# A gate bias as a two-row product instead of a 128-row one

**Profiler page.** The page is one execution under the profiler, slowest core; times in us unless marked ns, Lnnn a source line. Parts: engine busy times, 40 slices in busy tenths (PEclk is TensorE's granted clock), DMA queues, the critical chain, the costliest instruction groups (busy, mean ns, idle before and its releaser), DMA issues.

```text
span 932.8 us, 22960 instructions
## 1 busy us (share of the span) xinstructions
PE 845.2 (91%) x7263; PEld 699.5 (75%) x7264; DVE 626.3 (67%) x1427; ACT 490.1 (53%) x1429; POOL 496.3 (53%) x1040
## 2 busy tenths in 40 slices
PE   4699999999999999999999999999759999999994
PEld 3477777777776777776777776777449999999994
DVE  4677777777777787877777777777524545554552
ACT  4356556666556665566666566665434434343431
POOL 2345555545555446555455555455335666666662
PEclk9789999999999999999999999999959999999998
DMA  6001111000111000111010110010001111111110
GB/s 210 24 24 30 30 34 52 28 28 28 28 45 41 28 28 28 28 51 34 28 28 28 28 57 28 28 28 7 13 23 30 35 39 39 35 38 39 39 39 17
DMA packets 29497, 33.86 MB, mean 36 GB/s; under 512 B 5440, under 2 KB 26882, under 8 KB 29474
## 3 DMA queue, kind: packets, MB, share of 16 engines
q1 hardware_dynamic: 25250, 25.01, 8.9%
q0 software_dynamic: 4224, 8.56, 3.0%
HBM read 25.14 MB, written 8.55 MB: 36 GB/s over the span
## 4 chain that ended last, share of the span: by engine, by line
PE 70%; DVE 12%; issue 7%; ACT 5%; POOL 4%; DMA 1%; SPq 1%; POOLq 0%; ACTq 0%; DVEq 0%
PE bank L1075 43%; PE bank L1082 9%; DVE vbd L914 4%; PE bank L1221 4%; PE bank L1205 4%; POOL kself L448 3%; PE bank L1269 2%; DVE mx L843 2%; ACT probs2T L561 2%; DVE bank L845 2%; PE bank L1202 2%; DVE x1lo L895 1%; PE bank L1142 1%; PE bank L1059 1%; PE bank L1124 1%
## 5 line engine op out<-in xcount | busy, mean ns | idle before, releaser
L393 POOL TENSOR_TENSOR v<-ss,eps 128x1 f32<-128x1 f32 x129 | 24.2, 187 | 246.9 <-ACT junk L566 241.1
L843 DVE TENSOR_REDUCE mx<-bank 128x8 f32<-128x512 f32 x128 | 87.8, 686 | 28.6 <-PE bank L1269 21.4
L845 DVE TENSOR_TENSOR bank<-bank,mx 128x512 f32<-128x512 f32 x128 | 89.5, 700 | 4.4
L1082 PE MATMUL bank<-cst,probs 128*128 128x128 f32 x512 | 82.0, 284 | 8.3 <-ACT probs L630 5.7
L1075 PE MATMUL bank<-mlp_hi,dense_hi 128*128 x264 | 87.5, 334 | 1.3 <-DVE dense_lo L1019 1.1
L1075 PE MATMUL bank<-qkv_hi,x1hi 128*128 128x512 f32 x192 | 86.8, 452 | 0.0
L1075 PE MATMUL bank<-mlp_lo,dense_hi 128*128 x264 | 84.1, 321 | 0.0
L387 POOL TENSOR_TENSOR tick<-nhalf 1x1 f32<-1x1 f32 x261 | 48.0, 184 | 65.0 <-DVE probs L1025 42.2
L395 POOL TENSOR_TENSOR rstd<-v,nhalf 128x1 f32<-128x1 f32 x129 | 72.2, 560 | 10.1
L1075 PE MATMUL bank<-qkv_lo,x1hi 128*128 128x512 f32 x192 | 77.5, 404 | 0.0
L1082 PEld LDWEIGHTS bank<-cst,probs 128*128 128x128 f32 x512 | 58.0, 143 | 25.8 <-issue 11.9
(11 more groups left out here) (220 smaller groups left out, 2504.0 us busy)
## 6 DMA issues: line engine op xcount, KB each, us to landing
xcT<-in_xcT SPq DMA_DIRECT2D x32, 192.0 KB, 2.4
mlp_raw<-in_mlp_w SPq DMA_DIRECT2D x32, 134.0 KB, 2.4
xin<-in_x SPq DMA_DIRECT2D x32, 128.0 KB, 2.1
h_rows<-h SPq DMA_DIRECT2D x32, 128.0 KB, 2.1
cin<-in_ctx SPq DMA_DIRECT2D x32, 64.0 KB, 2.5
mlp_lo<-in_qkv_w SPq DMA_DIRECT2D x2, 768.0 KB, 7.5
mlp_lo<-in_l_w SPq DMA_DIRECT2D x1, 640.0 KB, 4.6
kself<-h_rows,gi POOLq DMA_INDIRECT x33, 2.9
```

The lines of the kernel that those rows point to most:

```text
L843: ve.tensor_reduce(ms, s3, AX.X, ALU.max).then_inc(m_done[h], 1)
L845: ve.tensor_tensor(s3, s3, ms.unsqueeze(2).to_broadcast([P, HH, SEQ]), ALU.subtract).then_inc(done[h], 1)
L1082: last = te.transpose(dst[:, t * P:(t + 1) * P], src[:, t * P:(t + 1) * P], ident)
```

**Old kernel.**

| what | before |
|---|---|
| time, median of 3 | 934.64 us |
| the profiled execution's own time | 934.68 us |
| its span | 932.8 us |
| TensorE products busy | 845.2 us (91%) |
| TensorE weight loads busy | 699.5 us (75%) |
| VectorE, ScalarE, GpSimd busy | 626.3, 490.1, 496.3 us |
| chain that ended last: TensorE | 70% |
| mean granted clock of TensorE | 0.972 |

**Reference program.**

```python
memory_proj = einsum('bme,de->bmd', memory, W_mem)
attn = softmax(einsum('bnd,bmd->bnm', hidden_states, memory_proj) / sqrt(D))
memory_context = einsum('bnm,bmd->bnd', attn, memory_proj)
gate_input = concatenate([hidden_states, memory_context], axis=-1)
gate = sigmoid(einsum('bnf,df->bnd', gate_input, W_gate) + b_gate)
fused = hidden_states + gate * memory_context
return _rmsnorm(fused, norm_w)
```

**Patch.** The ones and the bias become tensors of 2 partitions, and the bias product contracts over 2 rows instead of 128. The copy that filled the other rows with zeros is gone, and so is the wait behind it; the two remaining copies come ahead of ScalarE's wait for GpSimd's set-up, and the semaphore that counts them ends at 3 instead of 4.

```diff
@@ -81,7 +81,7 @@
         cst = sb("cst", CONST_COLS)
         ident = cst[:, CONST["ident"]]
         before = cst[:, CONST["before"]]
-        bias_w, ones_w = sb("bias_w", D, F32R), sb("ones_w", P, F32R)
+        bias2, ones2 = sb("bias2", D, F32R, 2), sb("ones2", P, F32R, 2)
         normw_bc = sb("normw_bc", D)
         wpost_bc = sb("wpost_bc", D)
         w_in = sb("w_in", KT)
@@ -318,8 +318,8 @@
                 sp.dma_start(dst, a[name]).then_inc(s_cw, 16)
             sp.dma_start(dense_raw, a["dense_w"]).then_inc(s_cw, 16)
             sp.dma_start(slot_token, a["empty_slots"]).then_inc(s_cw, 16)
-            sp.wait_ge(bias_split, 4)
-            sp.dma_start(bias_w[1:2, :].bitcast(F32), bias_lo.bitcast(F32)).then_inc(s_l0, 16)
+            sp.wait_ge(bias_split, 3)
+            sp.dma_start(bias2[1:2, :].bitcast(F32), bias_lo.bitcast(F32)).then_inc(s_l0, 16)
             sp.dma_start(token_i[:, :], a["token_ids"]).then_inc(s_cw, 16)
 
             def store(j, p):
@@ -537,11 +537,9 @@
             act.wait_ge(s_pe_set, 1)
             sc.activation(gw_hi[:, D:2 * D], B[2][:, 0:D], ACT.Copy).then_inc(s_hi, 1)
             act.wait_ge(s_vec, 80)
+            sc.activation(bias2[0:1, :], bias_raw, ACT.Copy).then_inc(bias_split, 1)
+            sc.activation(ones2[:, :], nhalf[0:2, :].to_broadcast([2, P]), ACT.Copy, scale=-2.0).then_inc(bias_split, 1)
             act.wait_ge(s_init, 28)
-            sc.activation(bias_w[:, :], hid[:, 0:D], ACT.Copy).then_inc(bias_split, 1)
-            act.wait_ge(bias_split, 1)
-            sc.activation(bias_w[0:1, :], bias_raw, ACT.Copy).then_inc(bias_split, 1)
-            sc.activation(ones_w[:, :], nhalf[:, :].to_broadcast([P, P]), ACT.Copy, scale=-2.0).then_inc(bias_split, 1)
 
             def split_qkv(k):
                 def step(j, p):
@@ -773,8 +771,8 @@
             ve.scalar_tensor_tensor(gw_lo[:, 0:D], wmT, 0.5, gw_hi[:, 0:D].bitcast(F32), ALU.mult, ALU.subtract)
             ve.tensor_tensor(gw_lo[:, D:2 * D], B[2][:, 0:D], gw_hi[:, D:2 * D].bitcast(F32), ALU.subtract).then_inc(s_read, 1)
             dve.wait_ge(s_vec, 80)
-            dve.wait_ge(bias_split, 2)
-            ve.tensor_tensor(bias_lo, bias_raw, bias_w[0:1, :].bitcast(F32), ALU.subtract).then_inc(bias_split, 1)
+            dve.wait_ge(bias_split, 1)
+            ve.tensor_tensor(bias_lo, bias_raw, bias2[0:1, :].bitcast(F32), ALU.subtract).then_inc(bias_split, 1)
             dve.wait_ge(s_init, 28)
 
             def split_qkv(k):
@@ -1114,8 +1112,8 @@
                        lambda: pe.wait_ge(xlo_done, j + 1), end=False)
                 if once(j):
                     pe.wait_ge(s_l0, 48)
-                    pe.wait_ge(bias_split, 4)
-                te.matmul(B[2][:, D:2 * D], ones_w[:, :], bias_w[:, :], start=False, stop=False, skip_group_check=True)
+                    pe.wait_ge(bias_split, 3)
+                te.matmul(B[2][:, D:2 * D], ones2[:, :], bias2[:, :], start=False, stop=False, skip_group_check=True)
 
             def scores0(j, p):
                 pe.wait_ge(xW_copied, j + 1)
```

**Estimate beforehand.** TensorE was taken to bound the kernel where the change acts. To 934.6 us it added about 3 us kept from a 2 to 8 us shape-change loss and took off 0.2 us for the set-up: about 937.4 us, range 934.0 to 941.5 us.

**Outcome.** Slower: a run takes 1.1% more time than it did.

The changed kernel takes 945.12 us, the median of 5 runs (943.94 to 945.50), against 934.68 us for the kernel before (5 runs, 933.27 to 935.94). The ratio is 1.0108 with a 95% interval of 1.0095 to 1.0122: slower by 10.4 us.

What follows compares the result with a forecast made beforehand.

Steps and rivals of the forecast that it cites:

- The direction: Whole kernel: slower, 937.4 us against 934.6 us; chance of slower by over 0.2% 0.57, within 0.2% 0.34.
- fewer rows make the product no shorter: Bias product on TensorE: 256 columns still stream past, so its 0.12 us place in each of 32 turns stays.
- The forecast's other side: Bias product: loading 2 weight rows shortens its place by up to 0.06 us, 2 us over 32 turns; faster by over 0.2%: 0.09.
- the shape costs at both sides: Around the two-row product: the array's shape changes going in and coming back to the 128*128 transposes, losing time each way.
- The term that was mis-sized: Shape change around the bias product: 0.03 to 0.12 us a side, 0.06 to 0.24 us a turn, 2 to 8 us.
- a part would be given back: TensorE's waits for GpSimd's keys (12.3 us) and VectorE's low part (6.2 us) shorten, leaving about 3 us of loss.
- The set-up: Before the turns: ScalarE drops a 0.4 us copy; at most 0.2 us comes off the path.

**Why the prediction was wrong.**

The direction was right and the size was not. The forecast was 937.4 us with a range of 934.0 to 941.5 us; the kernel took 945.12 us.

**The main cause.** The bias product of two rows uses a part of TensorE's array with fewer rows than its neighbours, which use all 128, and the change from one shape to the other and back costs 0.32 to 0.33 us in each of 32 turns. With nothing but the rows of the product changed, 64 rows gave 945.28 us and a stretch of 0.83 us around the product (from the last two gate products of x to the first one of the context), 65 rows gave 934.22 us and 0.50 us; the full product has 0.51 us. 32 times 0.32 us is 10.2 us, and the median grew by 10.4 us. That the two agree so well is partly luck. In the profiled executions the span grew by 9.9 us: 0.7 us ahead of the first bias product, 9.6 us in the 29 turns from the third one on, 0.33 us each, and about 0.1 us behind the last, while the two turns between the first bias product and the third grew shorter by 0.5 us although both paid the price too. There TensorE was granted its lower clock from 25 to 35 us before and not in the changed kernel; the clock as the cause of those 0.5 us fits the rows, and no run isolates it.

The Trainium skill, TensorEngine Tiling (Array Packing), section Tiling Modes, lists shapes of 128, 64 and 32 rows and says that "Changing tiling mode (not just tile) drains the TensorE". The step between 64 and 65 rows agrees with that list, and two two-row products in a row, which paid once, agree with the rule; how large the price is, the 0.32 us here, is the trace's.

**That fewer rows make the product no shorter** was right: before, the product took a place of 0.12 us, as the other products of 256 columns beside it did, while those of 512 columns took 0.23 us. A second two-row product right behind the first took 0.12 us too. The weight load fell only from a median of 192 ns to 181 ns when its rows fell from 128 to 2, and with 64 rows it was 183 ns, with 65 rows 192 ns, so that even this goes with the shape rather than with the rows. The Trainium skill, TensorE: Matmul & The Clock Gate, section Step-by-step: what each phase is for, says of the load that its time goes with the columns and that the row count doesn't matter; the trace agrees within those 11 ns. The forecast's other side, a product up to 0.06 us shorter and a kernel of 932.5 us, has no support.

**That the shape costs at both sides** was right in its mechanism: once on the way in and once on the way back. **The term that was mis-sized** is its price, put at 0.03 to 0.12 us a side, 0.06 to 0.24 us a turn. Measured are 0.09 us on the way in and 0.19 us on the way back to the two transposes, and 0.04 us more before the gate product behind them: 0.32 us. This alone was enough to miss: even 8 us, the upper end of that term, paid in full gives 942.4 us (934.6 + 8 - 0.2), 2.7 us under what was measured. It had been read from a hole of 0.23 us in the row of loads ahead of the 64*64 cross scores and from the part of a load that is hidden. That shows that a load starts late, but not when the next product would have started without the change, and it is a way in alone. The way back is the dearer one. The kernel before had a way back as well, from the cross scores to products of 128*128, and the row of loads stood still for 0.81 us ahead of it:

```profile
320.63 0.19 PEld L1075 LDWEIGHTS bank<-qkv_hi,x1hi 128*128 128x128 f32 x1 [0.81 <-issue]
```

Its product starts at 320.63 us too, so this load ran ahead of it by nothing.

**The step that failed outright** is that a part would be given back, because TensorE waits anyway for GpSimd's keys (12.3 us over 30 turns) and VectorE's low part (6.2 us); it cut 2 to 8 us to 3 us. The two waits were 12.7 and 6.2 us in the changed kernel. The reason is that the source of the wait starts from TensorE's own work behind the bias product: the gate products of the context, then the gate, then GpSimd's fusion and its expanded keys. The third of these gate products and the start of the keys, first before:

```profile
317.91 0.40 PE L1142 MATMUL bank<-gw_lo,achi 128*128 128x512 f32 x1
318.14 0.40 PE L1142 MATMUL bank<-gw_hi,aclo 128*128 128x512 f32 x1
...
320.82 1.90 POOL L448 TENSOR_TENSOR kself<-kT,cst 128x1024 f32<-128x1024 f32 x1
```

and then changed:

```profile
302.77 0.39 PE L1140 MATMUL bank<-gw_hi,aclo 128*128 128x512 f32 x1
...
305.45 1.89 POOL L448 TENSOR_TENSOR kself<-kT,cst 128x1024 f32<-128x1024 f32 x1
```

It is 2.68 us in both, and the same within 0.02 us in every turn from the third on: a later product makes the keys later by as much, and the wait stays. So the turns at full clock grew by 0.33 us each, the whole price, and with one more two-row product beside the first, 0.12 us of work a turn, by 0.12 us more. The listed wait for VectorE's values fell by 1.7 us, but that gave nothing either: with the product cut to two rows and the set-up left alone it was still 1.8 us, and the same 29 turns took 585.6 us against 585.4.

**The set-up** was to give back up to 0.2 us, since ScalarE drops a copy of 0.4 us. It gave nothing. The row of TensorE's weight loads that waits for the transfer of the bias's second row, first in the changed kernel:

```profile
19.61 0.28 PEld L1116 LDWEIGHTS bank<-bias,ones 2*128 2x128 f32 x1 [0.48 <-DMA bias<-x1hi]
```

and then in the kernel with the two-row product twice, which has the same set-up:

```profile
13.27 0.55 SPq L322 DMA_DIRECT2D bias<-x1hi  x1
...
18.94 0.49 PEld L1117 LDWEIGHTS bank<-bias,ones 2*128 2x128 f32 x2 [0.63 <-DMA bias<-x1hi]
```

In the latter the copies leave the transfer to be issued at 13.27 us, 0.41 us earlier than the 13.68 us of the kernel before, but the product that needs it starts at 18.94 us, against 18.88 us before. The transfer took 5.6 us from issue to landing instead of 5.2, so it landed no sooner, and TensorE, which was ready 0.4 us earlier, waited for it the longer, 0.63 us instead of 0.16. In the profiled execution of the changed kernel itself the load of `wpost_bc`, which ScalarE waits for ahead of these copies, let it go at 13.12 us instead of 12.27 us, and it was at 12.31 us in the kernel with the same set-up; so the 0.7 us ahead of its first bias product probably come from a load that varies, and not from the change; there is one profiled execution of each kernel to go by. With the old set-up and a product of two rows the kernel took 944.20 us.

**What stays open.** No run tells whether a product of two rows would pay beside one of 64, as both are narrow but not equally so, and none tells why the way back is the dearer one. Nor does any tell whether the 0.32 us are the array running empty or the two loads that are no longer hidden behind a product; both would show as these rows do.

**What to carry to other kernels.**

Where TensorE runs without gaps, as in the turns here, a product that contracts over 2 or over 64 rows between products of 128 is cheaper when it is filled up with zero rows to the shape of its neighbours: here the padding costs one set-up copy and saves 10 us. Where a narrow product must stay narrow, try it beside others of its shape, so that they share the way in and out; two products of two rows did so here. And before a part of a loss is written off against existing waits, follow the source of each wait back: if it starts from the engine that was delayed, it moves along.

**What the runs showed of the hardware that was not expected.**

- The step lies between 64 and 65 rows and is whole: 2 rows and 64 rows lose the same (0.83 us around the product), 65 rows lose nothing (0.50 us).
- The way back to the full array is dearer than the way out of it: 0.19 us against 0.09 us.
- The small transfer of the bias's second row took 5.2 us from issue to landing among the large loads of the start; issued 0.4 us earlier, in one execution, it took 5.6 us and served TensorE no sooner.
- The level of the clock in the first turns differed between the kernels: from 25 to 35 us it was the lower one with 128 and with 65 rows, and the full one in the four kernels with the short product, one profiled execution of each. TensorE's products of 512 columns start 0.43 us apart at the lower level and 0.23 us at the full one.
